# Complex attention layer on one core: waits reordered, no sums by TensorE at the end, the last quarter's measurement in two parts

## What was changed

- The encoder's transposes of the fourth quarter stand behind the merge product Mv(1, 0), not ahead of it.
- In the q and k products, "turn_back" of the pair before stands behind the last four tiles, not ahead of them. VectorE copies the last q tile in two halves, and the scores start after the first half; from the middle group on they wait for the second.
- One of VectorE's multiplications that spread the probabilities stands one step later (behind the first products of the last pair).
- In the back SyncE stores the last of the weight sums four weight loads later than before.
- For the first two quarters TensorE no longer adds the common product into the two others by an identity matrix. ScalarE copies all three products out, and VectorE adds them ("combine").
- The bias ahead of the layer norm no longer comes in by a product with a scaled diagonal. VectorE multiplies the product by the row norm's reciprocal and adds the bias in one pass, and the layer norm reads the result in SBUF.
- The last quarter's measurement is in two parts: the half of the contraction that belongs to the first unit stands ahead of the last unit's transposes, the other half behind them. The order of the tail's steps changes with it.
- The output's stores are issued by SyncE, not by ScalarE.

```diff
--- before.py
+++ after.py
@@ -58,8 +58,6 @@
 GQ = G // GB
 WSLOTS = 4
 STAGES = 3
-
-ADDED = (0, 1)
 FIRST_SPLITS = 3
 
 MV_DVE = ((1, 0), (1, 1))
@@ -72,7 +70,7 @@
 
 def front():
 
-    steps = [("enc",), ("Mv", 0, 0), ("Mv", 0, 1), ("zv",), ("encT",), ("Mv", 1, 0), ("Mv", 1, 1), ("V", 0)]
+    steps = [("enc",), ("Mv", 0, 0), ("Mv", 0, 1), ("zv",), ("encT", 0, 1, 2), ("Mv", 1, 0), ("encT", 3), ("Mv", 1, 1), ("V", 0)]
     for n in (2, 3):
         steps += [("Mv", 0, n), ("Mv", 1, n), ("V", n - 1)]
     steps += [("V", 3)]
@@ -80,15 +78,14 @@
         merges = [("M", t, e, n) for e in range(2) for n in range(N)]
         steps += [("z", t), merges[0], ("zsum", t)] + merges[1:]
     for c in range(C):
-        if c:
-            steps += [("score", c - 1)]
         steps += [("qk", c, 0, 0), ("qk", c, 0, 1)]
         if c:
             steps += [("turn", c - 1)]
-        steps += [("qk", c, 1, 0)]
+        steps += [("qk", c, 1, 0), ("qk", c, 1, 1)]
         if c:
             steps += [("turn_back", c - 1)]
-        steps += [("qk", c, 1, 1)]
+        if c < C - 1:
+            steps += [("score", c)]
     steps += [("score", C - 1), ("mix", 0), ("turn", C - 1), ("mix", 1), ("turn_back", C - 1), ("mix", 2), ("mix", 3)]
     return steps
 
@@ -131,12 +128,12 @@
             steps += [("form", bt - 1, 1)]
         steps += [t[2], ("cosines", u), ("half", u + 1), t[3], ("n2", u + 1), ("super", u), ("moments", u), ("unit", u + 1)]
     last = BT - 1
-    steps += [("meas", 0), ("evac", 0), ("meas", 1), ("evac", 1), ("adds", 0), ("adds", 1), ("supT", u), ("cosines", u + 1), ("squares", 0), ("squares", 1),
-              ("meas", 2), ("evac", 2), ("super", u + 1), ("supT", u + 1), ("form", last, 0), ("form", last, 1), ("square", 0), ("square", 1), ("amp", 0), ("combine", 2),
-              ("amp", 1), ("square", 2), ("meas", last), ("moments", u + 1), ("norm", last), *(("diag", b) for b in range(BT)), ("amp", 2)]
-    steps += [("evac", last), ("post", 0), ("pos", 0), ("square", last), ("post", 1), ("norml", 0), ("amp", last), ("pos", 1), ("out", 0), ("post", 2),
-              ("norml", 1), ("pos", 2), ("norml", 2)]
-    return steps + [("post", last), ("out", 1), ("out", 2), ("pos", last), ("norml", last), ("out", last)]
+    steps += [("meas", 0), ("evac", 0), ("meas", 1), ("evac", 1), ("supT", u), ("cosines", u + 1), ("form", last, 0),
+              ("meas", 2), ("evac", 2), ("super", u + 1), ("meas_first", last), ("supT", u + 1), ("form", last, 1), ("combine", 0), ("combine", 1), ("square", 0),
+              ("combine", 2), ("square", 1), ("amp", 0), ("square", 2), ("amp", 1), ("meas", last), ("moments", u + 1), ("norm", last), ("amp", 2)]
+    steps += [("evac", last), ("post", 0), ("square", last), ("pos", 0), ("post", 1), ("amp", last), ("norml", 0), ("pos", 1), ("norml", 1), ("post", 2),
+              ("pos", 2), ("out", 0), ("out", 1)]
+    return steps + [("post", last), ("pos", last), ("norml", 2), ("out", 2), ("norml", last), ("out", last)]
 
 
 def projections(bt):
@@ -154,7 +151,7 @@
     if s == "enc":
         return [(("enc", b), "enc_sum", 1) for b in range(BT)]
     if s == "encT":
-        return [(("encT", b), "gelu_ready", 4) for b in range(BT)]
+        return [(("encT", b), "gelu_ready", 4) for b in a]
     if s == "Mv":
         return [(("Mv", *a, hb), "mv_lo_ready", 1) for hb in range(KH)]
     if s == "zv":
@@ -169,7 +166,7 @@
         return [(("V", *a, bt, e), "v_ready", 1) for bt in range(BT) for e in range(2)]
     if s == "qk":
         c, t, part = a
-        return [(("qk", c, t, n, e), "qk_by_dve" if e else "qk_by_act", 1 if e else 1 + t)
+        return [(("qk", c, t, n, e), "qk_by_dve" if e else "qk_by_act", 1 + ((t, n) == (1, N - 1)) if e else 1 + t)
                 for n in (2 * part, 2 * part + 1) for e in range(2)]
     if s == "score":
         return [(("score", *a, gq, x), "sq_ready", 1) for gq in range(GQ) for x in range(2)]
@@ -182,10 +179,6 @@
                 for h in range(HALVES) for gh in range(2) for x in range(2)]
     if s == "attn":
         return [(("attn", *a, et, r), "ai_ready" if r else "ar_ready", 1) for et, r in projections(*a)]
-    if s == "meas" and a[0] in ADDED:
-        return [((s, *a, 2), "c_read", 1)]
-    if s == "adds":
-        return [(("meas", *a, q), "added_read", 1) for q in range(2)]
     if s == "meas" and a[0] < BT - 1:
         return [((s, *a, q), "meas_read", 1) for q in range(3)]
     if s == "inter" or s == "meas":
@@ -193,7 +186,7 @@
     if s == "supT":
         return [(("supT", *a), "st_ready", 1)]
     if s == "post":
-        return [(("post", *a), "post_m", 1)]
+        return [(("post", *a), "post_sum", 1)]
     return []
 
 
...
@@ -479,18 +470,11 @@
 
         def measured(eng, bt):
             if bt < BT - 1:
-                eng.wait_ge(sem("mri_ready"), 2 * sum(b not in ADDED for b in range(bt + 1)))
+                eng.wait_ge(sem("mri_ready"), 2 * (bt + 1))
             else:
                 eng.wait_ge(sem("r_ready"), common_at[("evac", bt)] + 1)
                 eng.wait_ge(sem("i_ready"), common_at[("evac", bt)] + 1)
 
-        def amp_count(bt):
-
-            return sum(1 if b in ADDED else 2 for b in range(bt))
-
-
-        def common_m(bt):
-            return R1[:, 1536 * bt + 1024:1536 * bt + 1536] if bt < BT - 1 else R1[:, 4608:5120]
 
         raw_m = [R1[:, 1536 * bt:1536 * (bt + 1)].rearrange("p (q f) -> p q f", q=3) for bt in range(BT - 1)]
 
@@ -600,7 +584,7 @@
                 if n == WSLOTS + 2:
                     added_up(8)
                     to_add(9)
-                if n == WSLOTS + 5:
+                if n == WSLOTS + 9:
                     added_up(9)
                 if n == 2:
                     last_out(sp)
@@ -620,6 +604,10 @@
                 sp.dma_start(Ms[j].rearrange("p k o -> p (k o)"), dwd[j, 4] if j < 2 else mr).then_inc(sem(f"in_m{j}"), 16)
             sp.dma_start(Wp.rearrange("p k o -> p (k o)"), wp).then_inc(sem("in_wp"), 16)
             sp.dma_start(prow, rows[0:1, 512:2048].rearrange("o (j f) -> o j f", j=3).to_broadcast([P, 3, 512])).then_inc(sem("in_post"), 16)
+            for bt in range(BT):
+                sp.wait_ge(sem("gelu_out"), bt + 1)
+                sp.dma_start(out[bt * P:(bt + 1) * P, :], X[bt][:, 1536:2048]).then_inc(sem("outs"), 16)
+            sp.wait_ge(sem("outs"), 16 * BT)
 
         @block.tensor
         def _(pe):
@@ -658,7 +646,7 @@
                                                w1s[:, e, k, :], start=k == 0, stop=k == KH - 1)
                         mm.then_inc(sem("tile_full"), 1)
                 if s == "encT":
-                    for b in range(BT):
+                    for b in a:
                         key = ("encT", b)
                         begin(key)
                         pe.wait_ge(sem("hn_ready"), 2 * (b + 1))
@@ -750,8 +738,12 @@
 
                     by_act = emptied[number[("qk", c, 1, N - 1, 0)]][1]
                     pe.wait_ge(sem("qk_by_act"), by_act - 1)
-                    read_of(pe, ("qk", c, 1, N - 1, 1))
+                    by_dve = emptied[number[("qk", c, 1, N - 1, 1)]][1]
+                    pe.wait_ge(sem("qk_by_dve"), by_dve - 1)
                     for gq in range(GQ):
+                        if gq == GQ // 2:
+
+                            pe.wait_ge(sem("qk_by_dve"), by_dve)
                         for x in range(2):
                             begin(("score", c, gq, x))
                         for g in range(GB):
@@ -836,27 +828,24 @@
                         for j in range(2):
                             mm = pe.transpose(bank(key)[:, (2 * r + j) * P:(2 * r + j + 1) * P], sup_of(u)[:, r, j * P:(j + 1) * P], idn[:])
                     mm.then_inc(sem("tile_full"), 1)
-                if s == "meas":
+                if s == "meas" or s == "meas_first":
+
                     (bt,) = a
-                    for q in (2, 0, 1) if bt in ADDED else range(3):
+                    order = [*chunks(bt, 0), *chunks(bt, 1)]
+                    now = order if bt < BT - 1 else order[0:2] if s == "meas_first" else order[2:4]
+                    for q in range(3):
                         key = ("meas", bt, q)
-                        begin(key)
+                        if now[0] == order[0]:
+                            begin(key)
                         pe.wait_ge(sem(f"in_m{q}"), 16)
-                        pe.wait_ge(sem("form_ready" if q == 2 else "st_ready"), 2 * (bt + 1))
-                        whole = q == 2 or bt not in ADDED
-                        for k in range(KD):
+                        pe.wait_ge(sem("form_ready" if q == 2 else "st_ready"), 2 * bt + (2 if now[-1] == order[-1] else 1))
+                        for k in now:
                             rhs = form(bt)[:, k, :] if q == 2 else S(bt)[:, q, k, :]
                             for o in range(KD):
                                 mm = pe.matmul(bank(key)[:, o * P:(o + 1) * P], Ms[q][:, k, o * P:(o + 1) * P], rhs,
```

(83 more changed lines are left out.)

## The program it belongs to

```python
B, IN, HID, D, N, OUT, H, HD = 512, 256, 256, 512, 4, 512, 8, 64

def _ln(x, g, b):
    m = x.mean(-1, keepdims=True)
    v = ((x - m) ** 2).mean(-1, keepdims=True)
    return (x - m) / jnp.sqrt(v + 1e-05) * g + b

def enc(W1, b1, g, be, W2, b2):
    h = jax.nn.gelu(_ln(x @ W1.T + b1, g, be), approximate=False)
    return (h @ W2.T + b2).reshape(Bsz, N, D)

sr, si = enc(er_...), enc(ei_...)
qr, kr, vr = heads(sr @ Wq_r.T + bq_r), ...      # and qi, ki, vi from si
ar = einsum('bhnd,bhmd->bhnm', qr, kr) + einsum('bhnd,bhmd->bhnm', qi, ki)
ai = einsum('bhnd,bhmd->bhnm', qi, kr) - einsum('bhnd,bhmd->bhnm', qr, ki)
mag = jnp.sqrt(ar ** 2 + ai ** 2 + 1e-08) * HD ** (-0.5)
w = jax.nn.softmax(mag, axis=-1)
out_r, out_i = ...                               # w times vr, w times vi
attn_r, attn_i = out_r @ Wo_r.T + bo_r, out_i @ Wo_i.T + bo_i
R = einsum('bnd,ned->bne', attn_r, int_Wr) - einsum('bnd,ned->bne', attn_i, int_Wi)
I = einsum('bnd,ned->bne', attn_r, int_Wi) + einsum('bnd,ned->bne', attn_i, int_Wr)
Ri, Ii, Rj, Ij = ...                             # R and I, broadcast over pairs of n
phase = jnp.arctan2(Ii * Rj - Ri * Ij, Ri * Rj + Ii * Ij)
f = jnp.cos(phase) * strength[..., None]
sup_r, sup_i = einsum('bijd,bjd->bd', f, R), einsum('bijd,bjd->bd', f, I)
norm = jnp.sqrt(jnp.sum(sup_r ** 2 + sup_i ** 2, axis=-1, keepdims=True) + 1e-08)
sup_r, sup_i = sup_r / norm, sup_i / norm
mr = sup_r @ meas_Mr.T - sup_i @ meas_Mi.T
mi = sup_r @ meas_Mi.T + sup_i @ meas_Mr.T
amp = jnp.sqrt(mr ** 2 + mi ** 2)
out = jax.nn.gelu(_ln(amp @ post_W.T + post_b, post_g, post_be), approximate=False)
```

## Where the time went without the edit

| | before |
|---|---|
| time, median of 3 runs | 696.27 us (694.75 to 697.75) |
| the profiled execution's own time | 697.11 us |
| its span | 695.3 us |
| TensorE (PE) busy | 667.4 us, 96% |
| VectorE (DVE) busy | 441.5 us, 64% |
| ScalarE (ACT) busy | 264.4 us, 38% |
| GpSimd (POOL) busy | 137.5 us, 20% |
| mean granted TensorE clock, share of full speed | 0.99 |

### One profiled run, no edit

The page is one execution under the profiler, slowest core; times in us unless marked ns, Lnnn a source line. Parts: engine busy times, 40 slices in busy tenths (PEclk is TensorE's granted clock), DMA queues, the critical chain, the costliest instruction groups (busy, mean ns, idle before and its releaser), DMA issues.

```text
span 695.3 us, 10503 instructions
## 1 busy us (share of the span) xinstructions
PE 667.4 (96%) x4424; PEld 560.4 (81%) x4424; DVE 441.5 (64%) x614; ACT 264.4 (38%) x369; POOL 137.5 (20%) x94
## 2 busy tenths in 40 slices
PE   7899999999999999999899989999999999999994
PEld 6588887887887878778888878888888888899861
DVE  4963343454113374756680469986999899699876
ACT  3551020211225465554652242534244363323435
POOL 1532031123216858554320000000000000000000
PEclk9999999999999999999999999999999999999998
DMA  7456326572013218692125992096018304880001
GB/s 273 161 221 225 122 121 234 206 267 81 1 63 120 62 67 210 147 218 90 57 76 235 265 377 84 17 342 246 0 54 304 127 1 133 304 335 1 1 1 61
DMA packets 20991, 102.70 MB, mean 148 GB/s; under 512 B 2496, under 2 KB 2752, under 8 KB 14032
## 3 DMA queue, kind: packets, MB, share of 16 engines
q1 hardware_dynamic: 17472, 89.95, 38.3%
q10 hardware_dynamic: 3472, 12.08, 4.4%
HBM read 79.98 MB, written 22.04 MB: 147 GB/s over the span
## 4 chain that ended last, share of the span: by engine, by line
PE 81%; DVE 8%; POOL 4%; ACT 2%; issue 2%; DMA 1%; SPq 0%; ACTq 0%; DVEq 0%
PE bank L634 46%; PE bank L827 24%; PE bank L850 6%; PE bank L765 3%; POOL sq L1541 2%; POOL sq L1538 2%; DVE R L1208 1%; DMA ring<-in_wv 1%; DVE R L1351 1%; DVE R L1170 1%; DVE R_split L1355 1%; PE bank L711 1%; DVE R L1286 0%; PE bank L859 0%; PE bank L867 0%
## 5 line engine op out<-in xcount | busy, mean ns | idle before, releaser
L634 PE MATMUL bank<-R_split 128*128 128x512 f32 x1136 | 273.2, 392 | 1.3 <-DVE R_split L1355 1.0
L634 PEld LDWEIGHTS bank<-R_split 128*128 128x128 f32 x1136 | 213.4, 189 | 48.4 <-issue 2.8
L827 PE MATMUL bank<-R 128*128 128x256 f32 x768 | 168.7, 382 | 2.4 <-issue 2.4
L827 PEld LDWEIGHTS bank<-R 128*128 128x128 f32 x768 | 146.5, 192 | 22.8 <-issue 2.8
L634 PE MATMUL bank<-R_split,ring_split 128*128 128x512 f32 x400 | 103.3, 392 | 0.0
L634 PEld LDWEIGHTS bank<-R_split,ring_split 128*128 128x128 f32 x400 | 74.9, 188 | 15.8 <-issue 0.2
L1518 POOL TENSOR_TENSOR R_split<-ring,R_split 128x1024 fp32r<-128x1024 f32 x17 | 43.5, 2585 | 121.0 <-ACT R_split L897 106.7
L1271 DVE COPY R<-bank 128x512 f32<-128x512 f32 x16 | 11.1, 692 | 62.0 <-PE bank L634 59.7
L850 PE MATMUL bank<-R,ring 128*128 128x128 f32 x384 | 43.4, 275 | 0.8 <-ACT R L1097 0.8
L850 PEld LDWEIGHTS bank<-R,ring 128*128 128x128 f32 x384 | 43.2, 192 | 1.1 <-issue 1.0
L953 ACT ACTIVATE R<-bank 128x512 f32<-128x512 f32 x16 | 9.6, 598 | 79.2 <-PE bank L634 73.1
(11 more groups left out here) (147 smaller groups left out, 751.6 us busy)
## 6 DMA issues: line engine op xcount, KB each, us to landing
R<-weight_sums SPq DMA_DIRECT2D x23, 1024.0 KB, 6.0
R<-in_wint SPq DMA_DIRECT2D x21, 1024.0 KB, 6.0
weight_sums<-R SPq DMA_DIRECT2D x20, 512.0 KB, 3.2
values<-R ACTq DMA_DIRECT2D x16, 512.0 KB, 2.6
R<-values SPq DMA_DIRECT2D x8, 1024.0 KB, 14.7
ring<-in_wv SPq DMA_DIRECT2D x2, 1024.0 KB, 6.6
ring<-in_w2i SPq DMA_DIRECT2D x2, 1024.0 KB, 7.2
ring<-in_wk SPq DMA_DIRECT2D x2, 1024.0 KB, 7.0
```

The source lines that it names most:

```text
L634: mm = pe.matmul(dst, lhs[x], rhs[y], start=start and n == 0, stop=stop and n == 2)
L827: mm = pe.matmul(bank(key)[:, n * EC:(n + 1) * EC], A[:, q, k, at:at + P], wp_[place][:, n, k, :], start=k == 0 and n == 0, stop=k == KD - ...
```

## Forecast, written ahead of the run

TensorE, busy for 96% of the span, was taken to bound the kernel ahead of the tail, VectorE to set the end. Front -3.0 us plus tail +3.3 us gave +0.3 us: 696.6 us, range 693.8 to 699.6 us.

## On the chip

Slower: a run takes 1.3% more time than it did.

| | before | after |
|---|---|---|
| time, median | 697.01 us (4 runs, 694.75 to 699.82) | 705.53 us (4 runs, 705.44 to 711.09) |
| ratio to before | | 1.0133, 95% interval 1.0101 to 1.0165 |
| span of the profiled execution | 695.3 us | 703.7 us |
| TensorE busy | 667.4 us | 663.5 us |
| VectorE busy | 441.5 us | 446.5 us |

The account below looks back on a forecast made before the run.

Parts of the forecast that it names:

- a front 3 us shorter: Ahead of the tail: less TensorE waiting at score starts and transposes back, short transposes hidden; gain about 3 us.
- a tail 3.3 us longer: From the last quarter's measurement on: TensorE loses products, but VectorE sets the end; grows by about 3.3 us.
- the store put later: SyncE's queue: only the strongest way to the other side had it matter, ending a 2.4 us weight-load stall; not expected.
- the four starts of the scores: Scores: TensorE waits 0.9 us at each; halving VectorE's last copy releases the first scores 0.35 us sooner, 1.4 us over four.
- the transposes back: Behind the last qk products: moving the transpose back there removes its own wait of 1.0 us.
- short transposes hidden in the gap: Gap left behind the last qk products: three short transposes hidden there, some 0.6 us gained.
- The encoder's transposes: Front: the wait of 2.2 us stays, since the product put ahead of the fourth block needs the same bank.
- this stall of 2.4 us: TensorE's stall on a weight load: taken to wait for transfers ahead of it, which stay.
- its strongest rival: Later store ends the 2.4 us weight-load stall and the tail hides more: 692.5 us; faster by over 0.5% given 0.14.
- additional VectorE passes: Tail: four additions for the combinations and four bias passes, 0.70 us per 512 columns, 5.6 us in all.
- 2 us lost at the last sum: Tail: the last sum waits for transposes coming about 2.5 us later; some 2 us of this is lost.
- VectorE's pauses: Tail: pauses that VectorE had before the change take back about 4.3 us.

## Review

### Why the prediction was wrong

The forecast was 696.6 us, no change, as the sum of a front 3 us shorter and a tail 3.3 us longer. The measured time was 705.53 us against 697.01 us. The main cause is the store of the last weight sums, issued four weight loads later. With that line alone put back, the changed kernel took 700.23 us; with that line alone moved, the kernel before took 703.85 us against 696.92 us. The traces, whose spans differ by 8.4 us, give these parts. Lost are 7.6 us by the late store, 3.4 us in the tail (from the first product of the measurement to the end) and 1.4 us by a stall on a weight load that got longer. Gained are 0.7 us by the reordered front and 3.4 us ahead of the first scores, of which some 2 us come and go from one execution to the next.

**The step that failed: the store put later was held to be harmless.** The prediction weighed it only as something that might end a stall on a weight load, and asked what stands behind it in SyncE's queue. It did not ask who waits for it to land. ScalarE does, ahead of its copy of the first unit's transposes, because that copy writes over the buffer that the store reads. Issued at 404 us the store had landed long before; issued at 451.4 us, behind a 2 MB reload and a 1 MB weight load, it held ScalarE for 15.3 us, until 463.1 us. VectorE stood still for 12.8 us behind ScalarE and TensorE for 4.3 us behind VectorE, and the 96 products that followed took 1.7 us longer, with a granted clock of 0.71 in their first 5 us. From the projection behind the first 96 products of interference to the first measurement, the changed kernel takes 200.29 us, and 192.72 us with the store back: the late store costs 7.6 us. In the kernel before it costs 7.75 us (200.49 against 192.74 us). With the store just as late but reading from a buffer that the copy does not write, the changed kernel takes 193.37 us there: 6.9 us came back. Of the 0.65 us that stay, 0.40 us are a wait for a weight load. The Trainium skill's "DMA: Bandwidth & Descriptors", section "Queues, rings and completion order", says that each DMA engine consumes the descriptors of a queue in ring order. The trace agrees as far as it shows this: the 2 MB reload, the 1 MB weight load and the 1 MB of stores, issued from 447.2 us on with the stores last, took until about 463 us.

**The front: the sign was right, the size was not.** The prediction gave it 3 us: 1.4 us at the four starts of the scores, where the last copy is cut in two halves, 1.0 us at the transposes back, 0.6 us for short transposes hidden in the gap. From the end of the products ahead of the first scores (225.8 us before, 222.4 us after) to the first projection the traces have 134.4 us before and 133.7 us after, 0.7 us gained. The starts of the first three scores wait 0.5 to 0.6 us, not 0.9 us, as forecast, and the wait at the transposes back is gone. But at the fourth scores TensorE waits 1.6 us, more than the 0.9 us of before. In VectorE's timeline its multiplication of 2.3 us that spreads the probabilities, moved one step later, now stands ahead of the softmax of the third pair, and its last copies come late; no run moved this pass alone. At the transposes of the squared magnitudes ("turn") 0.8 us more is waited. The prediction had neither loss. Taken alone, the front's part of the change took 694.68 us against 696.92 us, ratio 0.9983 (0.9958 to 1.0009), which is not told from no change.

**The encoder's transposes: the argument held, the first trace hid it.** Before, TensorE waits 2.2 us at the transposes of the encoder's fourth quarter. The prediction said that this wait stays, since the product put ahead of them needs the same bank. In the changed kernel's trace it is absent, but there the VectorE pass that ends it came early (from 29.7 us, where it came from 31.4 us before). With the late store put back, which touches nothing at this place, the changed order had the wait again, 2.57 us, ahead of the product. The wait comes and goes with the execution, in the changed order too. Whether the order spares something else there stays open: after the wait the old order shows a granted clock of 0.51 (0.61 in a second trace) from 33 to 36 us, the new one 1.00, in the one trace that has the wait.

**A longer stall on a weight load.** The prediction took this stall of 2.4 us, in the first interference, to stay; its strongest rival had the late store end it. It is 2.4 and 3.0 us in the two traces with the old front, the second with the late store, and 3.4 to 3.9 us in the four with the new one, with the store late or not. So the late store does not end it. In all six traces SyncE issues the transfers ahead of the stall at the same distance from the first projection (the last of them 39.4 us behind it), but the stall ends 45.2 us behind the projection before and 46.6 us after: these transfers were not issued later, they landed later. No run here separates why, so it stays open.

**The tail: right, 3.3 us forecast, 3.4 us measured.** The forecast had 5.6 us of additional VectorE passes and 2 us lost at the last sum, less 4.3 us that VectorE's pauses take back. In the tail VectorE was busy for 5.1 us more, the wait at the last sum grew by 2.3 us, and its other pauses shrank by 4.0 us. VectorE became what sets the end. Its timeline shows the predicted place of loss, the pass that stands ahead of the additions and waits for the later transposes, 3.5 us where it was 1.3 us before:

```profile
660.07 0.69 DVE L1417 TENSOR_TENSOR R<-R 128x512 f32<-128x512 f32 x1
...
664.31 0.42 DVE L1422 TENSOR_TENSOR R<-R 128x256 f32<-128x256 f32 x1 [3.54 <-ACT R L1074]
...
664.65 0.68 DVE L1345 TENSOR_TENSOR R<-R 128x512 f32<-128x512 f32 x1
```

TensorE, with less work, now waits twice in the tail, 2.2 and 1.7 us at the last product. Here removing products from the busiest engine bought nothing, as the tail grew all the same. The changes in the tail (the sums, the bias, the measurement in two parts, the stores by SyncE) were only run together, so what each is worth is not shown.

### What to carry to other kernels

Before a transfer is moved, look up everything that waits for its landing, buffer reuse above all, and not only what stands behind it in its queue: here a store that had been issued 46 us ahead of its first waiter became a wait of 15 us when it was issued behind 3 MB of loads. An engine that works through its list in order passes such a wait on to the engines that it feeds, here 12.8 us to VectorE and 4.3 us to TensorE. When work is taken from the busiest engine, ask in that stretch alone which engine gets it and whether that one will now set the end.

### What the runs showed of the hardware

The same VectorE pass took from 0.40 to 2.54 us here, and differently from one execution to the next. The eight passes that scale the encoder's output (durations in ns: shortest, median, longest) in the kernel before, and in the changed kernel with the store's buffer exchanged, which leaves these passes as they are:

```profile
L1208 DVE TENSOR_SCALAR R<-R x8: 406/1421/2544, 20.6 to 29.1; 128x256 f32<-128x256 f32 x8
```

```profile
L1175 DVE TENSOR_SCALAR R<-R x8: 402/408/2498, 20.7 to 27.2; 128x256 f32<-128x256 f32 x8
```

Together they were busy 11.0 us in the first and 6.8 us in the second. In the changed kernel they took 9.0 us, and 10.9 us with the late store put back, which is far behind them. GpSimd runs subtractions of about 2.4 us beside them: four back to back where VectorE took 11.0 us,

```profile
21.85 9.52 POOL L1518 TENSOR_TENSOR R_split<-ring,R_split 128x1024 fp32r<-128x1024 f32 x4 [4.73 <-ACT R_split L897]
```

and two, with a pause before the next pair, where it took less (a pause of 0.5 us with 6.8 us, of 0.2 and 0.4 us in the two traces with 9.0 us). The longest VectorE passes are about as long as one of these. This fits the Trainium skill, "SBUF — State Buffer", section "Who interferes with whom", by which VectorE in some modes and GpSimd take a shared port pair in turn, each for a whole instruction. The three traces in which the passes end by 29.9 us and 6.8 to 9.0 us were busy have no wait of TensorE at this place; the three with 11.0 us have one of 2.2 to 2.6 us. This goes some way to explain why the executions of one kernel lie in two groups some 3 to 4 us apart (693.6 to 694.7 and 697.6 to 699.4 us with the front's part alone). The three traces without the wait took 705.55, 698.59 and 694.72 us, each in the lower group of its kernel; the trace before, with the wait, took 697.11 us, where its kernel's groups are 694.4 to 695.4 and 696.7 to 698.5 us. A stretch at half clock adds to this in one trace:

```profile
335.66 8.75 PE L789 MATMUL bank<-R 128*64 128x128 f32 x128 [0.29 <-DVE R L1320]
```

These 128 products, in the changed kernel with the late store put back, took 7.21 us in the changed kernel itself. The granted clock from 336 to 338 us was 0.50, the lower of the two levels (1.2 GHz), after waits of 1.3 and 0.3 us; after the same waits it stayed at full in the changed kernel. The wait of 2.6 us at 30 us and these 1.5 us make 4.1 us; at the first projection this trace is 3.7 us behind that of the changed kernel, about what lies between the two groups. That the slow clock belongs to the upper group is not shown, as one trace alone has it at this place.
